# Row padding to 64 and a mask added on VectorE in the attention scores of a Macaron block

### What is the reference?

```python
qkv = x @ W_attn + b_attn                      # 16 heads of 8 channels, T = 256
att = jnp.einsum('bhqd,bhkd->bhqk', q, k) * scale
att = jnp.where(causal[None, None, :, :], att, -jnp.inf)
att = jax.nn.softmax(att, axis=-1)
y = jnp.einsum('bhqk,bhkd->bhqd', att, v)
return y @ W_proj + b_proj
```

### Which lines change?

The rows of the row maxima become 64 wide (`mparts_wide`, zeros behind the 8 that carry data; `mT` and `select` have 128 partitions), so that `max_T` and the two `less_` products of `weights` work on 64 columns or rows. TensorE no longer adds the causal mask to the scores that go to the maxima: VectorE reads each of the eight blocks of a unit with a `tensor_tensor_reduce` that adds the mask (or zeros), takes the maximum into `mraw`, and writes the sums to a buffer that nothing reads (`masked`, in the idle part of `by_token`). In the diff `of` is 128 x 128 for the first 128 queries and 128 x 256 for the last.

```diff
@@ -41,6 +41,7 @@
 ROUND = 1.5 * 2.0 ** 23
 EW = 2 * F + C
 NEG = -1e30
+NEG_BELOW = 1e8
 H, D = 16, 8
 SCALE = D ** -0.5
 GRP = 4
...
@@ -58,8 +58,8 @@
 K_ID, K_TRI = 0, 128
 K_E, K_BASE, K_ROW, K_ROW128, K_BASEP = 256, 272, 288, 289, 290
 K_U = 291
-K_MQ, K_MK = 323, 451
-K_SEL = 579
+K_Z, K_MQ, K_MK = 323, 451, 579
+K_SEL = 707
 K_EW = K_SEL + GRP * P
 K_NUM = K_EW + E
 K_NONE = K_NUM + NT * TOPK
...
@@ -220,9 +220,9 @@
         w_out = sb("w_proj_sb", [P, C])
         bqk = sb("bqk", [P, 2])
         identb = sb("identb", [P, P], BF16)
-        mask_q = sb("mask_q", [P, P], BF16)
+        masked = by_token[:, SLOTS * QT * GRP * VW:SLOTS * QT * GRP * VW + 3 * GRP * P]
         mask_k = sb("mask_k", [P, P], BF16)
-        select = sb("select", [MAXROWS, GRP, P], BF16)
+        select = sb("select", [P, GRP, P], BF16)
         a_st6 = sb("a_st6", [P, QUAD, 6])
         a_mv = sb("a_mv", [P, QUAD, 2])
         a_ve = sb("a_ve", [P, QUAD])
...
@@ -233,9 +233,10 @@
         rest = [buf.rearrange("p a n f -> p (a n f)") for buf in (sig, upc)]
 
         stack = [sb(f"{n}_stack", [P, SLOTS // 2, H // 2, QUAD * P], BF16) for n in "qk"]
-        mraw = sb("mraw", [P, QT, GRP])
-        mparts = sb("mparts", [P, QT, MAXP, GRP], BF16)
-        mT = sb("mT", [MAXROWS, 2, QT * P], BF16)
+        mraw = sb("mraw", [P, 2, QT, GRP])
+        mparts_wide = sb("mparts", [P, QT, HALF], BF16)
+        mparts = mparts_wide[:, :, 0:MAXP * GRP].rearrange("p t (a g) -> p t a g", a=MAXP)
+        mT = sb("mT", [P, 2, QT * P], BF16)
         pT = sb("pT", [P, 2, 3 * GRP * P])
         w_tile = pT.rearrange("p a w -> p (a w)").rearrange("p (u w) -> p u w", u=UNROLL)
 
...
@@ -607,7 +608,7 @@
                 n = t * UNITS + s
                 act.wait_ge(a_mTp, n + 1)
                 beyond_first(act, a_st, n - 1)
-                nc.scalar.activation(mT[:, s % 2, :], bank[7][0:MAXROWS, 0:QT * P], ACT.Identity, scale=-1.0).then_inc(a_mT, 1)
+                nc.scalar.activation(mT[:, s % 2, :], bank[7][:, 0:QT * P], ACT.Identity, scale=-1.0).then_inc(a_mT, 1)
 
             def exp(t, s):
                 n = t * UNITS + s
...
@@ -794,16 +795,19 @@
 
                 n = t * UNITS + s
                 dve.wait_ge(a_s, n + 1)
+                ch.mark(nc.vector.memset(spare[:, :], 0.0))
+                for g in range(GRP):
+                    for qt in range(QT):
+                        of = bank[0][:, g * P:(g + 1) * P] if qt == 0 else bank[1 + g % 2][:, g // 2 * T:(g // 2 + 1) * T]
+                        lag = kc[:, K_MQ:K_MQ + P] if qt == 0 else kc[:, K_Z:K_Z + T]
+                        last = nc.vector.tensor_tensor_reduce(masked[:, (3 * g + qt) * P:(3 * g + 2 * qt + 1) * P], of, lag, 1.0, NEG * NEG_BELOW, ALU.add, ALU.max, mraw[:, s % 2, qt, g:g + 1])
+                        last.then_inc(a_read, 1)
+                dve.wait_ge(a_read, n * 2 * GRP + 2 * GRP)
 
                 beyond_first(dve, a_mTp, n)
-                ch.mark(nc.vector.tensor_reduce(mraw[:, 0, :], bank[0][:, :].rearrange("p (g k) -> p g k", g=GRP), AX.X, ALU.max))
-                nc.vector.tensor_reduce(mraw[:, 1, :].rearrange("p (x a) -> p a x", a=2), banks[:, 1:3, :].rearrange("p a (x k) -> p a x k", x=2),
-                                        AX.X, ALU.max).then_inc(a_read, 1)
+                ch.mark(nc.vector.tensor_copy(mparts[:, :, 0, :], mraw[:, s % 2, :, :]))
                 ch.wait()
-                dve.wait_ge(a_read, n + 1)
-                ch.mark(nc.vector.tensor_copy(mparts[:, :, 0, :], mraw[:, :, :]))
-                ch.wait()
-                nc.vector.tensor_tensor(mparts[:, :, 1, :], mraw[:, :, :], mparts[:, :, 0, :], ALU.subtract).then_inc(a_max, 1)
+                nc.vector.tensor_tensor(mparts[:, :, 1, :], mraw[:, s % 2, :, :], mparts[:, :, 0, :], ALU.subtract).then_inc(a_max, 1)
 
             def divide(b):
 
...
@@ -874,12 +878,12 @@
                 ch.mark(nc.vector.memset(macc[:, :, :], 0.0))
 
                 nc.vector.tensor_copy(identb[:, :], ident).then_inc(s_asetup, 1)
-                nc.vector.tensor_copy(mask_q[:, :], kc[:, K_MQ:K_MQ + P]).then_inc(s_asetup, 1)
                 nc.vector.tensor_copy(mask_k[:, :], kc[:, K_MK:K_MK + P]).then_inc(s_asetup, 1)
                 nc.vector.memset(zeros[:, C:ROW], float(2 * (N * TOPK + TILES * P))).then_inc(s_number, 1)
                 nc.vector.memset(ysum[:, :], 1.0).then_inc(a_ysum, 1)
                 nc.vector.memset(xs[:, 0:QT, :], 0.0).then_inc(s_asetup, 1)
-                nc.vector.tensor_copy(select[:, :, :].rearrange("p a k -> p (a k)"), kc[0:MAXROWS, K_SEL:K_SEL + GRP * P]).then_inc(s_asetup, 1)
+                nc.vector.tensor_copy(select[:, :, :].rearrange("p a k -> p (a k)"), kc[:, K_SEL:K_SEL + GRP * P]).then_inc(s_asetup, 1)
+                ch.mark(nc.vector.memset(mparts_wide[:, :, :], 0.0))
 
             for f in range(2):
                 def stats(q):
...
@@ -1172,19 +1176,19 @@
                 n, v, j = t * UNITS + s, s // GRP, s % GRP
                 if j == 0 and v % 2 == 0:
                     pe.wait_ge(a_stack[v // 2], (t + 1) * 32)
-                beyond_first(pe, a_read, n)
+                beyond_first(pe, a_read, n * 2 * GRP)
                 q, k = stack
 
                 def early(g):
                     r, pair, m, o = head(s, g)
                     return nc.tensor.matmul(bank[0][:, g * P:(g + 1) * P], q[r, pair, m, o:o + P], k[r, pair, m, o:o + P],
-                                            start=g == 0, stop=False)
+                                            start=g == 0, stop=g == GRP - 1)
 
                 def late(g):
                     r, pair, m, o = head(s, g)
                     c = g // 2 * T
                     return nc.tensor.matmul(bank[1 + g % 2][:, c:c + T], q[r, pair, m, o + P:o + T], k[r, pair, m, o:o + T],
-                                            start=g // 2 == 0, stop=False)
+                                            start=g // 2 == 0, stop=g // 2 == 1)
 
                 late(1)
                 early(0)
...
@@ -1195,20 +1199,14 @@
                 pe.wait_ge(a_s_low, n + 1)
                 early(1)
                 late(2)
-                early(3)
-                nc.tensor.matmul(bank[0].rearrange("p (g k) -> p g k", g=GRP), identb[:, :],
-                                 mask_q[:, :].unsqueeze(1).to_broadcast([P, GRP, P]), start=False, stop=True)
-                for a in range(2):
-                    last = nc.tensor.matmul(bank[1 + a].rearrange("p (g k) -> p g k", g=2)[:, :, P:T], identb[:, :],
-                                            mask_q[:, :].unsqueeze(1).to_broadcast([P, 2, P]), start=False, stop=True)
-                last.then_inc(a_s, 1)
+                early(3).then_inc(a_s, 1)
 
             def max_T(t, s):
                 n = t * UNITS + s
                 pe.wait_ge(a_max, n + 1)
                 for qt in range(QT):
                     for r in (0, HALF):
-                        last = nc.tensor.matmul(bank[7][r:r + MAXP * GRP, qt * P:(qt + 1) * P], mparts[:, qt, :, :].rearrange("p a g -> p (a g)"),
+                        last = nc.tensor.matmul(bank[7][r:r + HALF, qt * P:(qt + 1) * P], mparts_wide[:, qt, :],
                                                 identb[:, :], start=True, stop=True)
                 last.then_inc(a_mTp, 1)
 
...
@@ -1221,7 +1219,7 @@
                 q, k = stack
                 def maxima(g):
                     r = slot_of(s, g) % 2 * HALF
-                    return slice(r, r + MAXP * GRP)
+                    return slice(r, r + HALF)
 
                 def less_first(g):
                     nc.tensor.matmul(bank[3 + g % 2][:, g // 2 * T:(g // 2 + 1) * T], select[maxima(g), g, :], mT[maxima(g), s % 2, :],
```

More of the change, by code:

```diff
@@ L51 @@
 MAXP = 2
-MAXROWS = HALF + MAXP * GRP
 SLOTS = 4
@@ L1136, in attention_tensor @@
             pe.wait_ge(s_watt, 64)
-            pe.wait_ge(s_asetup, 5)
+            pe.wait_ge(s_asetup, 4)
             def rows_T(x):
```

### What does the profiler show before the change?

The page is one execution under the profiler, slowest core; times in us unless marked ns, Lnnn a source line. Parts: engine busy times, 40 slices in busy tenths (PEclk is TensorE's granted clock), DMA queues, the critical chain, the costliest instruction groups (busy, mean ns, idle before and its releaser), DMA issues.

```text
span 995.4 us, 18856 instructions
## 1 busy us (share of the span) xinstructions
PE 676.3 (68%) x6219; PEld 388.8 (39%) x6220; DVE 475.1 (48%) x1709; ACT 299.5 (30%) x555; POOL 338.2 (34%) x348
## 2 busy tenths in 40 slices
PE   2346277877524999989998999895937218767730
PEld 2333155645401444535453545452413216545520
DVE  6634244544424546454645464573433405444437
ACT  3101044343200333433342344231212114444310
POOL 2765625555520102020202010206062734555550
PEclk9999999898955889988998899786667559899865
DMA  8111222222115405050505040401010142222217
GB/s 244 58 46 40 80 77 72 77 71 71 45 57 189 170 23 191 1 174 19 190 2 176 17 169 1 170 2 43 1 43 14 46 92 73 72 71 75 74 40 251
DMA packets 83352, 82.82 MB, mean 83 GB/s; under 512 B 10374, under 2 KB 74332, under 8 KB 83164
## 3 DMA queue, kind: packets, MB, share of 16 engines
q1 hardware_dynamic: 68508, 55.69, 18.3%
q0 software_dynamic: 10368, 23.15, 6.7%
q10 hardware_dynamic: 4416, 3.16, 1.1%
HBM read 41.92 MB, written 39.99 MB: 82 GB/s over the span
## 4 chain that ended last, share of the span: by engine, by line
PE 43%; issue 26%; DVE 11%; another core or an unknown queue 7%; DMA 4%; ACT 4%; SPq 3%; ACTq 1%; POOL 1%; DVEq 0%; POOLq 0%
PE banks L1509 7%; PE banks L1519 5%; PE banks L1227 3%; PE banks L1286 3%; PE banks L1236 3%; PE banks L1452 2%; DVE x_resident L1127 2%; PE banks L1262 2%; PE banks L1240 1%; PE banks L1489 1%; PE banks L1186 1%; PE banks L1199 1%; PE banks L1148 1%; PE banks L1211 1%
## 5 line engine op out<-in xcount | busy, mean ns | idle before, releaser
L582 POOL DMA_INDIRECT results_by_token<-ysb,goes_to x160 | 158.1, 988 | 159.0 <-DVE ysb L1116 115.2
L616 ACT ACTIVATE pT<-banks 128x1536 f32<-128x1536 f32 x64 | 92.7, 1449 | 106.7 <-PE banks L1264 101.6
L1509 PE MATMUL banks<-xT,pT 128*64 128x128 f32 x1280 | 100.4, 302 | 20.6 <-ACT xT L727 14.4
L720 ACT ACTIVATE pT<-w_experts 128x384 f32 x160 | 74.8, 518 | 122.4 <-DMA tab<-tabc 48.1
L799 DVE TENSOR_REDUCE mraw<-banks 128x4 f32<-128x512 f32 x64 | 44.2, 691 | 131.2 <-PE banks L1211 89.8
L1519 PE MATMUL banks<-pT,row_buf 128*64 128x128 f32 x640 | 72.8, 300 | 27.9 <-issue 27.6
L549 POOL DMA_INDIRECT rows_by_expert<-by_token,posi x80 | 77.2, 965 | 41.6 <-issue 22.8
L1509 PEld LDWEIGHTS banks<-xT,pT 128*64 128x64 f32 x1280 | 78.1, 150 | 33.4 <-issue 30.8
L1096 DVE SCALAR_TENSOR_TENSOR sig<-banks,sig 128x256 f32<-128x256 f32 x80 | 33.9, 424 | 110.7 <-ACT sig L732 74.7
L1236 PE MATMUL banks<-q_stack,k_stack 64*128 64x256 bf16 x256 | 78.5, 307 | 0.0
L800 DVE TENSOR_REDUCE mraw<-banks 128x4 f32<-128x1024 f32 x64 | 77.7, 1214 | 0.0
(11 more groups left out here) (188 smaller groups left out, 1197.2 us busy)
## 6 DMA issues: line engine op xcount, KB each, us to landing
xt<-rows_by_expert SPq DMA_DIRECT2D x160, 64.5 KB
q_stack<-q_by_part SPq DMA_DIRECT2D x8, 1024.0 KB, 6.4
k_stack<-k_by_part SPq DMA_DIRECT2D x8, 1024.0 KB, 5.5
q_by_part<-q_parts SPq DMA_DIRECT2D x16, 384.0 KB, 3.2
k_by_part<-k_parts SPq DMA_DIRECT2D x16, 384.0 KB, 3.1
yg<-results_by_token POOLq DMA_DIRECT2D x8, 512.0 KB, 4.5
results_by_token<-ysb,goes_to POOLq DMA_INDIRECT x160
x_resident<-in_x SPq DMA_DIRECT2D x8, 256.0 KB, 5.5
```

What stands on the lines that cost most here:

```text
L582: pool.indirect_dma_start(out=results_dram, out_offset=bass.IndirectOffsetOnAxis(ap=goes_to[:, 2 * k + i:2 * k + i + 1], axis=0), in_=ysb[ ...
L616: nc.scalar.activation(pT[:, s % 2, :], banks[:, 3:6, :].rearrange("p a q -> p (a q)"), ACT.Exp, scale=SCALE).then_inc(a_exp, 1)
L720: last = nc.scalar.activation(w_tile[:, 2 * k + i, :], w_all[:, bass.ds(experts[key][k % 2 * 2 + i], EW)], ACT.Identity)
L1509: last = nc.tensor.matmul(bank[2 + k % 2][h * HALF:(h + 1) * HALF, at:at + P], w_tile[:, 2 * k + i, which * F + h * HALF:which * F + (h + ...
```

### How fast was the old version?

| | |
|---|---|
| time, median of 3 runs | 992.21 us (988.59 to 994.83) |
| profiled execution: its time, its span | 997.06 us, 995.4 us |
| TensorE busy | 676.3 us (68%) |
| VectorE busy | 475.1 us (48%) |
| ScalarE busy | 299.5 us (30%) |
| mean granted TensorE clock | 0.838 of full speed |
| 470 to 520 us: TensorE, VectorE busy, granted clock | 47.88 us, 28.14 us, 0.93 |
| 520 to 570 us: TensorE, VectorE busy, granted clock | 45.17 us, 23.92 us, 0.86 |

### What happened to the run time?

Faster: a run takes 7.6% less time than it did.

| | before | after |
|---|---|---|
| time, median of 10 runs | 994.86 us (988.59 to 1003.78) | 918.83 us (915.93 to 919.71) |
| span of the profiled execution | 995.4 us | 913.3 us |
| first to last of the 64 exponentials | 326.9 to 760.1 us: 433.2 us | 321.8 to 678.4 us: 356.6 us |

The ratio is 0.9241, 95% interval 0.9218 to 0.9263: 76 us less. The kernel is faster, and by more than was forecast. The stretch of the exponentials, that is, the attention, shortens by 76.6 us; it holds nearly all of the gain. The spans of the two profiled executions differ by 82.1 us, and 5.1 us of that lie before the first exponential. Before the change the attention lasts to 760 us, not to 700 us as the text on the kernel before has it.

A forecast was written before the change was run, and what follows sets the result against it. VectorE was to bound the attention at about 5.6 us a unit, 0.4 us under 6.06: 26 us over 64 units, taken as 14 us net. That gave 978 us, range 942 to 1020 us.

The forecast's parts named there:

- TensorE sets the pace: In the attention before the change: TensorE's products fill nearly the whole chain; units follow after 4.8 us, 6.06 us on average.
- the 0.54 us of the mask's products: In the attention's scores: TensorE loses the two mask steps, 0.54 us of the chain.
- VectorE was to set the pace: In the attention after the change: VectorE's reads and other work bound a unit at about 5.6 us, against TensorE's 5.0.
- TensorE's unit: In the attention: TensorE's time per unit falls by 1.04 us, to a mean near 5.0 us.
- allowances: Over the attention: bunched units and a lower clock from TensorE's new gaps give some back, leaving 14 of 26 us.
- VectorE's circle: Per attention unit: scores 0.57, hand-overs 0.2 and reads 3.7 us make 4.5 us; with about 1 us other work, about 5.6.
- the eight steps: VectorE's mask-and-maximum reads of a unit: four of 0.30 and four of 0.43 us, 2.9 us, about 3.7 us with read-outs.
- each read-out: In VectorE's reads of a unit: reading out each of eight maxima may add 0.1 us.
- the size of the padding: In the products of the weights: with 64 rows everywhere the array's halves may work side by side, guessed 0.5 us a unit.
- The bunched work: VectorE's other work in the attention, about 1 us a unit, is bunched at the combination and gives some gain back.
- fear of a lower clock: In the attention: TensorE's new gaps lower its clock and give back part of the 26 us; no separate size given.

### Why was the prediction wrong?

**The main cause of the outcome is the padding.** Padding the rows of the maxima to 64, with nothing else changed, took the kernel to 937.08 us, ratio 0.9418: 58 us of the 76. The sixteen products of the weights fall from 1.76 to 0.79 us a unit.

**What was right.** The prediction said that TensorE sets the pace of the attention before the change, and that it would lose the 0.54 us of the mask's products and some of the time of the weights' products. Both happened, and the kernel got faster as forecast.

**The step that failed most: VectorE was to set the pace.** The prediction had TensorE's unit fall by 1.04 us, from 6.06 to about 5.0 us. Over 64 units that is 67 us, and taken from 992 us it would have given about 925 us, near the 918.83 us measured. It kept only 26 us of it, and after allowances 14 us, because it put VectorE's circle (scores, hand-over, reads, other work) at 5.6 us a unit. (Its terms, 0.57, 0.2, 3.7 and 1 us, add up to 5.5 us; the difference is small beside the error.) The circle was wrong in its largest term: 3.7 us for the eight steps in which VectorE adds the mask and takes the maxima. They take 2.31 us. The prediction reckoned 4 x 0.30 + 4 x 0.43 = 2.9 us, which fits their busy times (0.29 and 0.42 us), and 0.1 us for each read-out. But consecutive steps overlap by 0.07 to 0.08 us, as the two reductions of before did (692 ns busy, 0.61 us to the next start), and a read-out starts together with the next step. A sum of busy times was used where the spacing of starts was wanted. With 2.31 us the circle in a unit with no other work on VectorE is 0.57 + 0.2 + 2.31 = 3.1 us, below the 3.6 us or so after which such units follow each other, and TensorE goes on setting the pace there. Over 400 to 600 us a unit takes 5.13 us, close to the 5.0 us that the prediction had for TensorE. That closeness is in part luck: with the padding's true 0.97 us the same sum gives 896 us, and it is the waits, told below, that bring it back up.

A run that had the padding and no mask at all, with the two reductions kept, took 910.2 us against 918.83 us: the eight steps cost about 1.0%, between 5 and 10 us. The mask's change of engine alone, with 8 rows kept, took 981.61 us, ratio 0.987. On top of the padding it is worth about 18 us, of the 35 us that the mask's products took from TensorE.

**The second step that failed: the size of the padding.** The prediction saw that the products of the weights alternate between 8 and 64 rows and that those of the scores seem to run in both halves at once, and then guessed 0.5 us a unit. It measured 0.97 us. The rows before gave a better estimate: the score products take 0.57 us for half as many columns, twice that is 1.14 us, and 1.76 - 1.14 = 0.62 us. This estimate too was low, and why the products take 0.79 us and not 1.14 us stays open. 64 x 0.47 us is 30 us that the prediction left out.

**The bunched work was seen rightly, and the change is only partly to blame for it.** In the units where VectorE combines the experts' results for a coming pair of batch rows, TensorE now waits 20.2 us in 6 units against 11.4 us. All of TensorE's waits on VectorE grew from 21.5 to 43.4 us, which takes back 22 of the 96 us that the two cuts are worth. But the wait behind the combination is 20.5 us in the run without the eight steps too: the faster TensorE causes it. The prediction's fear of a lower clock did not come true for the whole change: the granted clock over the attention is 0.84 after and 0.83 before. With the mask's change alone it was 0.80, the cause of which stays open.

**The mechanism of the padding.** Before the change, products of the weights with 8 and with 64 rows start 0.21 us apart (timeline: start us, us, what):

```profile
539.42 0.28 PE L1227 MATMUL banks<-mT,select 8*128 8x256 bf16 x1
539.63 0.28 PE L1236 MATMUL banks<-q_stack,k_stack 64*128 64x256 bf16 x1
```

In the changed kernel the same two sorts of product, both with 64 rows, start 0.01 us apart:

```profile
483.39 0.27 PE L1234 MATMUL banks<-q_stack,k_stack 64*128 64x256 bf16 x1
483.40 0.27 PE L1225 MATMUL banks<-mT,select 64*128 64x256 bf16 x1
```

Two runs tell what decides it. With 32 rows in place of 64 the products took 1.76 us and the kernel 995.35 us, ratio 0.9999. With 8 rows kept and only the order changed, so that products with equal row counts stand together (3 changes in place of 7), they took 1.32 us and the kernel 971.92 us, ratio 0.976. So a product with another row count than the one before does not start beside it but 0.16 or 0.21 us behind it; neighbours with equal row counts in different halves run at once. The Trainium skill, page "TensorEngine Tiling (Array Packing)", section "Tiling Modes", says that changing the tiling mode, and not just the tile, drains TensorE; these runs agree, with 0.44 us a unit for four changes fewer, 0.11 us each on average. The Trainium skill, in the same section of "TensorEngine Tiling (Array Packing)", lists 64 and 32 rows as different modes, and the run with 32 rows agrees with that.

### What carries over to other kernels?

Where small products share the array with larger ones, give all of them the same row count by padding with zeros, or, for less than half the gain here (ratio 0.976 against 0.9418), order them so that equal ones stand together; look in the chain of waits for a product that comes 0.16 or 0.21 us behind the one before wherever the row count changes. Cost a row of short VectorE instructions by the spacing of their starts, not by their busy times. When the engine that sets the pace gets faster, ask where the next one is bunched: here about a quarter of the cut came back as waits behind VectorE's combination and its like.

### What did the runs show of the hardware?

- A product with 8, 32 or 64 contracted rows is busy for the same time, within 2%: the means are 301 ns for 8 x 256 before, 297 ns for 32 x 256 in the run with 32 rows and 298 ns for 64 x 256 in the changed kernel. ScalarE's move of the padded rows takes 384 ns against 379 ns. So the padding cost next to nothing here; the loss is in the change of row count.
- `max_T`, whose products now give 64 columns in place of 8, takes 0.23 us in the chain; before it took 0.21 or 0.23 us.
- A VectorE step that keeps a maximum is two instructions in the trace. The read-out (0.08 us) starts with the next step and adds nothing to the spacing: the next step starts 0.21 us after one of 128 elements and 0.35 us after one of 256. The Trainium skill, page "VectorE: DVE Perf Modes", section "Two Vector instructions with no wait between them", also says that an operation which writes out its accumulator is two instructions; the trace agrees, with 512 steps and 512 read-outs.
